# DLRM tower on one core: layer 2 of the head in fp32r with high and low parts, h1 split by ScalarE and VectorE, layer 1's bias moved into a free row

## The chip, the cores and the metric

The kernel runs on one core of a Trainium2 chip. The metric is the device time of one execution in microseconds (us), median over the runs.

## The reference

For each of 2048 samples 26 embedding rows of 128 values are looked up. Together with the dense vector they make 27 vectors; all 351 pairwise dot products, the dense vector and the dense vector once more go through three fully connected layers.

```python
e = jnp.stack([tbl_0[ids[:, 0]], ..., tbl_25[ids[:, 25]]], axis=1)
combined = jnp.concatenate([dense_features[:, None, :], e], axis=1)
interactions = jnp.einsum('bfd,bgd->bfg', combined, combined)
interactions_flat = interactions[:, iu0, iu1]          # upper triangle
z = jnp.concatenate([dense_features, interactions_flat], axis=1)
h = jnp.concatenate([z, r_dense_features], axis=1)     # 2048 x 607
h = jnp.maximum(h @ W_top1 + b_top1, 0.0)              # 512
h = jnp.maximum(h @ W_top2 + b_top2, 0.0)              # 256
y = h @ W_top3
```

## The kernel before

The batch is worked through in 8 turns of 256 samples (SPAN), numbered 0 to 7. Each turn has two halves of 128 samples, b = 0 and 1. Every engine has a program written out by hand; the engines meet at semaphores only. Turn 0 is written separately, since the tables are still being loaded and split then. Turns 1 to 7 are loops: TensorE's covers 1 to 7, those of VectorE and ScalarE cover 1 to 6, with turn 7 written behind them. After that comes a tail, the head of turn 7.

**Two ways to an embedding.** Ten small tables lie in SBUF as fp32r high and low parts. For each, VectorE compares the ids with row numbers and writes a one-hot matrix of 128 x 2048 (`make_onehot`, L470, three buffers). TensorE multiplies it with the high part (L318) and the low part (L319), 16 matmuls of 256 columns per table. ScalarE moves each result into `vecT` (`move_lookup`, L580). The other 16 tables are gathered from HBM by GpSimd, 32 indirect DMAs per turn (L291). TensorE turns their rows around in packs of four (`transpose`, L334), and ScalarE and VectorE move the packs (L593, L477).

**Pair products.** For each half, `gram(b)` on TensorE makes 128 small matmuls (L355), 64 into bank pair psT and 64 into psG. ScalarE copies two quarters of each to `gsb` (L602) and VectorE the other two (L451). SyncE then spreads `gsb` by 9 DMAs per half into `terms` (`spread`, L182), 128 rows that lie as layer 1 wants them. Table HEIGHT says how many rows each of the nine DMAs fills; its sum is 128.

**The head**, one turn behind the lookups. `high_terms` on ScalarE (L607) and `low_terms` on VectorE (L500) split `terms` into fp32r parts. `layer1(m, c)` for four chunks c of 128 hidden units is 12 fp32r matmuls each (L372, L373, L377) into bank c % 2 of psM. `relu1(m, c)` on ScalarE (L611) reads that bank, adds the bias `b1s` and writes fp32 `h1`; it raises `mlp_moved`, on which chunk c + 2 waits, since it writes the same bank. `layer2` (L384) is a plain fp32 matmul of `w2s` and `h1`, 8 per turn, each of which the trace shows as two instructions. It comes in pieces: two matmuls of chunk 0 (FIRST) between the transposes of packs 1 and 2, two more (SECOND) and all four of chunk 1 behind pack 3. `relu2`, `layer3` and `store_y` end it.

**Order of a turn on TensorE:** lookups 0 to 6, packs 0 and 1 of half 0, lookup 7, packs 2 and 3, lookups 8 and 9; layer 1 chunk 0; gram of half 0; layer 1 chunks 1, 2, 3; packs 0 and 1 of half 1; layer 2 FIRST; packs 2 and 3; layer 2 SECOND and chunk 1; gram of half 1; layer 3.

**Order of a turn on VectorE** (the loop of `one_turn`). The first of the three one-hot matrices of the next turn reuses the buffer of lookup 9, so it waits for the end of that lookup, and for its ids in the bank psI (`spread_ids`, L556):

```python
for u in range(HOTS, LOOKUPS - 1): make_onehot(turn, u)
low_terms(turn - 1, 0); low_terms(turn - 1, 1)
make_onehot(turn, LOOKUPS - 1)
if more:
    for u in range(HOTS): make_onehot(turn + 1, u)
gram(turn, 0)
for k in V_PACKS[1]: pack(turn, 1, k)
gram(turn, 1)
```

**Order on ScalarE after the lookups:** relu1 of chunk 0, gram of half 0, relu1 of chunks 1 to 3, packs 0 and 2 of half 1, relu2, gram of half 1, the store.

Of the kernel before, what the change touches and what calls it, by code (L numbers as in the profile page):

```python
# [30 lines left out]
ROWS = P // QUADS  # L31
# [6 lines left out]

HEIGHT = [2, 5, 8, 11, 14, 18, 20, 24, 26]
TRIPLES = len(HEIGHT)  # L40
OFFSET = [sum(HEIGHT[:t]) for t in range(TRIPLES)]
assert sum(HEIGHT) == P
COLS = 3
# [14 lines left out]

def build(nc, dense_t, gather_ids, lookup_ids, gather_tables, lookup_tables, w_terms, b1, w2, b2, w3, out):
    fp32, f32r, i32 = mybir.dt.float32, mybir.dt.float32r, mybir.dt.int32  # L60
    ACT = mybir.ActivationFunctionType
    ALU = mybir.AluOpType

    with ExitStack() as ctx:
        def sbuf(name, shape, dtype=fp32, stack=ctx):
            return stack.enter_context(nc.sbuf_tensor(name, shape, dtype))
# [4 lines left out]
        def sem(name):  # L71
            return ctx.enter_context(nc.semaphore(name))
# [5 lines left out]
        w1_low = sbuf("w1_low", [P, TERMS, HIDDEN1], f32r)  # L78
        h1 = sbuf("h1", [P, CHUNKS1, SPAN])
        terms_high = sbuf("terms_high", [P, 2, TERMS, P], f32r)  # L80
# [8 lines left out]
        terms = sbuf("terms", [P, 2, TERMS, P])  # L89
        y = sbuf("y", [1, SPAN])  # L90
        w2s = sbuf("w2s", [P, CHUNKS1, HIDDEN2])
        w3s = sbuf("w3s", [P, CHUNKS2])
        b1s = sbuf("b1s", [P, CHUNKS1])
        b2s = sbuf("b2s", [P, CHUNKS2])
# [5 lines left out]
        table_low = [sbuf(f"table_low{t}", [P, BLOCKS, D], f32r) for t in range(LOOKUPS)]  # L100
        onehot = [sbuf(f"onehot{n}", [P, BLOCKS, SPAN], f32r) for n in range(HOTS)]
        row_number = sbuf("row_number", [P, BLOCKS])

# [83 lines left out]
        def _(sp):  # L187
# [14 lines left out]
            def spread(turn, b, triples=TRIPLES):  # L202

                sp.wait_ge(scalar_gram, turn * 4 + 2 * b + 2)
                sp.wait_ge(vector_gram, turn * 4 + 2 * b + 2)
                for t in range(triples):
                    spread_triple(sp, b, t)
# [17 lines left out]
            load_ids(0, 4)  # L225
            sp.dma_start(w2s[:, :, :], w2.rearrange("(k p) n -> p k n", p=P)).then_inc(constants_in, 16)
            sp.dma_start(w3s[:, :], w3).then_inc(constants_in, 16)
            sp.dma_start(b1s[:, :], b1).then_inc(constants_in, 16)
            sp.dma_start(b2s[:, :], b2).then_inc(constants_in, 16)
# [67 lines left out]
        def _(pe):  # L297
# [62 lines left out]
            def layer1(m, c):  # L360
                if c == 0:
                    pe.wait_ge(high_ready, m * 2 + 2)

                    pe.wait_ge(mlp_moved, m * STEPS)
                    pe.wait_ge(item_low, ITEMS)
                    pe.wait_ge(constants_in, 16 * 4)
                elif c >= 2:
                    pe.wait_ge(mlp_moved, m * STEPS + c - 1)
                w = slice(c * P, (c + 1) * P)
                o = psM[:, c % 2, 0:SPAN]  # L370
                for j in range(TERMS):
                    pe.matmul(o, w1_high[:, j, w], terms_high[:, :, j, :], start=j == 0, stop=False)  # L372
                    pe.matmul(o, w1_low[:, j, w], terms_high[:, :, j, :], start=False, stop=False)  # L373
                if c == 0:
                    pe.wait_ge(low_ready, m * 2 + 2)
                for j in range(TERMS):
                    last = pe.matmul(o, w1_high[:, j, w], terms_low[:, :, j, :], start=False, stop=j == TERMS - 1)  # L377
                last.then_inc(mlp_ready, 1)

            def layer2(m, c, chunks):  # L380

                pe.wait_ge(mlp_moved, m * STEPS + max(chunks[-1] + 1, CHUNKS1 - 1 + c))
                for k in chunks:
                    last = pe.matmul(psM[:, c % 2, 0:SPAN], w2s[:, k, c * P:(c + 1) * P], h1[:, k, :],  # L384
                                     start=k == 0, stop=k == CHUNKS1 - 1)
                if chunks[-1] == CHUNKS1 - 1:
                    last.then_inc(mlp_ready, 1)
# [73 lines left out]
        def _(dve):  # L461
# [56 lines left out]
            for k in V_PACKS[1][1:]:  # L518
                pack(0, 1, k)
            make_onehot(1, 1)  # L520
            gram(0, 1, True)
            low_table(3)
            make_onehot(1, 2)

            def one_turn(turn, more):
                for u in range(HOTS, LOOKUPS - 1):
                    make_onehot(turn, u)
                low_terms(turn - 1, 0)
                low_terms(turn - 1, 1)
# [12 lines left out]
            low_terms(TURNS - 1, 0)  # L542
            low_terms(TURNS - 1, 1)

        @block.scalar
        def _(act):
# [62 lines left out]
            def relu1(m, c):  # L609
                act.wait_ge(mlp_ready, m * STEPS + c + 1)  # L610
                act.activation(h1[:, c, :], psM[:, c % 2, 0:SPAN], ACT.Relu, bias=b1s[:, c:c + 1])\  # L611
                   .then_inc(mlp_moved, 1)

# [5 lines left out]
            def store_y(m):  # L619
                act.wait_ge(mlp_ready, m * STEPS + STEPS)  # L620

                act.wait_ge(y_stored, m * 16 + 16)
                act.activation(y[:, :], psM[0:1, 0, 0:SPAN], ACT.Copy).then_inc(mlp_moved, 1)
                act.wait_ge(mlp_moved, m * STEPS + STEPS)
                act.dma_start(out[:, bass.ds(m * SPAN, SPAN)], y[:, :]).then_inc(y_stored, 16)

# [29 lines left out]
            raw_to_bank(2)  # L656
            act.wait_ge(constants_in, 16 * 4)
            gram(0, 0, True)
            for k in S_PACKS[1]:
                pack(0, 1, k)  # L660
            raw_to_bank(3)
            spread_ids(1, 2)
            gram(0, 1, True)
# [105 lines left out]
```

## Time and profile before

| | |
|---|---|
| median of 3 runs | 374.34 us (374.29 to 374.74) |
| profiled execution, its own time | 373.74 us |
| its span | 371.9 us |
| mean granted TensorE clock | 0.982 |
| TensorE busy (PE) | 343.0 us, 92% |
| VectorE busy (DVE) | 249.8 us, 67% |
| GpSimd busy (POOL) | 251.6 us, 68% |
| ScalarE busy (ACT) | 194.9 us, 52% |

One profiled execution was recorded by instruction. Busy is the time in which an engine has an instruction under way; for TensorE, whose matmuls overlap, the distance between two starts says more than the length of one. The granted clock is 1.00 at 2.4 GHz and 0.50 at 1.2 GHz.

### The profile page before, as it was taken

The page shows a single profiled execution, that of the slowest core. Times are in us where ns is not written, and L with a number is a line of the kernel's source. Part 1 is how long each engine was busy: PE and PEld are TensorE (multiplying, and loading weights), DVE is VectorE, ACT ScalarE, POOL GpSimd, SP SyncE. Part 2 cuts the span into 40 slices and gives each one's busy share as a digit, 9 for nine tenths or more (in the row PEclk, how much of TensorE's full clock was granted, in tenths as well). Part 3 has the DMA queues.
Part 4 walks back from the last instruction along what each step waited for, and adds up shares of the span by engine and source line. Part 5 has one row for each costly group of instructions (what it writes and reads, how often), then busy time and mean ns, then how long its engine had stood idle before and what let it go on. Part 6 is the DMA issues. An engine that isn't in the chain of part 4 may idle for free.

```text
span 371.9 us, 10104 instructions
## 1 busy us (share of the span) xinstructions
PE 343.0 (92%) x4128; PEld 325.1 (87%) x4128; DVE 249.8 (67%) x187; ACT 194.9 (52%) x345; POOL 251.6 (68%) x268
## 2 busy tenths in 40 slices
PE   0998775999999999999999999999999999999667
PEld 0897775999899998999899999999899999999565
DVE  3799586979279664969389645978398737933210
ACT  2589855474445653474446544474447444554322
POOL 2777778877777777777777777777777777771000
PEclk9999898999999999999999999999999999999969
DMA  6995413242233513342332523342333423221000
GB/s 241 393 365 145 115 55 108 62 121 82 78 90 94 148 57 101 96 125 80 89 89 86 141 65 96 99 139 60 106 99 93 111 66 102 59 63 39 10 15 0
DMA packets 22816, 38.89 MB, mean 105 GB/s; under 512 B 6921, under 2 KB 11665, under 8 KB 22801
## 3 DMA queue, kind: packets, MB, share of 16 engines
q1 hardware_dynamic: 14316, 21.24, 18.0%
q0 software_dynamic: 8192, 16.79, 16.6%
q10 hardware_dynamic: 292, 0.67, 0.5%
q8 instruction: 8, 0.13, 0.1%
q14 instruction: 8, 0.06, 0.1%
HBM read 35.52 MB, written 0.01 MB: 96 GB/s over the span
## 4 chain that ended last, share of the span: by engine, by line
PE 74%; POOL 7%; DVE 5%; ACT 4%; DMA 4%; issue 4%; SPq 2%; DVEq 0%; POOLq 0%
PE psT L318 16%; PE psT L319 15%; PE psT L355 8%; PE psG L355 8%; PE psM L384 7%; POOL rows L291 6%; PE psM L372 4%; PE psM L373 4%; PE psM L377 4%; PE psT L334 3%; PE psG L334 3%; DMA raw_table<-tbl 3%; DVE table_low L495 2%; PE psM L392 2%; POOL w_low L274 1%
## 5 line engine op out<-in xcount | busy, mean ns | idle before, releaser
L291 POOL DMA_INDIRECT rows<-tbl,idx x256 | 244.3, 954 | 84.0 <-issue 76.4
L470 DVE TENSOR_TENSOR onehot<-psI,row_number 128x2048 fp32r<-128x2048 f32 x80 | 178.5, 2284 | 35.5 <-ACT psI L556 22.6
L318 PE MATMUL psT<-onehot,table_high 128*128 128x256 f32 x608 | 150.4, 289 | 5.2 <-DVE table_low L495 3.9
L319 PE MATMUL psT<-onehot,table_low 128*128 128x256 f32 x608 | 147.9, 285 | 0.0
L318 PEld LDWEIGHTS psT<-onehot,table_high 128*128 128x128 f32 x608 | 117.3, 193 | 8.6 <-issue 7.4
L319 PEld LDWEIGHTS psT<-onehot,table_low 128*128 128x128 f32 x608 | 117.6, 193 | 0.0
L580 ACT ACTIVATE vecT<-psT 128x256 f32<-128x256 f32 x80 | 51.5, 644 | 63.3 <-PE psT L319 63.3
L451 DVE COPY gsb<-psT 27x432 f32<-27x432 f32 x32 | 19.4, 606 | 35.2 <-PE psT L355 34.7
L372 PE MATMUL psM<-terms_high,w_high 128*128 128x256 f32 x128 | 34.1, 298 | 6.5 <-ACT terms_high L607 6.5
L355 PEld LDWEIGHTS psT<-vecT 128*64 128x64 f32 x1024 | 32.5, 142 | 7.0 <-issue 5.0
L355 PE MATMUL psT<-vecT 128*64 128x54 f32 x1024 | 34.6, 228 | 3.3 <-ACT vecT L580 2.3
L556 ACT ACTIVATE psI<-ids 128x512 f32<-128x512 int32 x40 | 26.7, 668 | 13.4 <-DMA ids<-lookup_ids 11.5
L355 PE MATMUL psG<-vecT 128*64 128x54 f32 x1024 | 33.3, 223 | 0.0
L373 PE MATMUL psM<-terms_high,w_low 128*128 128x256 f32 x128 | 33.2, 290 | 0.0
L355 PEld LDWEIGHTS psG<-vecT 128*64 128x64 f32 x1024 | 31.9, 139 | 0.1
L372 PEld LDWEIGHTS psM<-terms_high,w_high 128*128 128x128 f32 x128 | 25.4, 199 | 7.4 <-ACT terms_high L607 7.0
L384 PE MATMUL psM<-h,w2s 128*128 128x256 f32 x128 | 30.2, 380 | 0.7 <-ACT h L611 0.7
L611 ACT ACTIVATE h<-psM,b1s 128x256 f32<-128x256 f32 x32 | 15.1, 473 | 26.8 <-PE psM L377 26.8
L602 ACT ACTIVATE gsb<-psT 27x432 f32<-27x432 f32 x32 | 16.7, 521 | 23.5 <-PE psT L355 23.3
L384 PEld LDWEIGHTS psM<-h,w2s 128*128 128x128 f32 x128 | 23.2, 190 | 3.3 <-ACT h L611 0.8
L373 PEld LDWEIGHTS psM<-terms_high,w_low 128*128 128x128 f32 x128 | 25.5, 199 | 0.0
L315 PE MATMUL psT<-onehot,raw_table 128*128 128x256 f32 x64 | 15.7, 412 | 9.4 <-DVE onehot L470 9.4
(34 smaller groups left out, 286.6 us busy)
## 6 DMA issues: line engine op xcount, KB each, us to landing
ids<-lookup_ids SPq DMA_DIRECT2D x40, 256.0 KB
raw_table<-tbl SPq DMA_DIRECT2D x9, 512.0 KB, 10.5
rows<-tbl,idx POOLq DMA_INDIRECT x256
raw_w<-w_terms SPq DMA_DIRECT2D x5, 256.0 KB, 12.5
terms<-dense_t SPq DMA_DIRECT2D x8, 128.0 KB, 2.5
terms<-gsb SPq DMA_DIRECT2D x15, 39.0 KB
terms<-gsb SPq DMA_DIRECT2D x15, 36.0 KB
raw_table<-tbl ACTq DMA_DIRECT2D x1, 512.0 KB, 6.5
```

The lines of the kernel that those rows point to most:

```text
L291: pool.indirect_dma_start(out=rows[b][:, s, :], out_offset=None, in_=table, in_offset=bass.IndirectOffsetOnAxis(ap=idx[:, 2 * turn + b, s: ...
L318: pe.matmul(o, table_high[u][:, k, :], hot, start=k == 0, stop=False)
L319: last = pe.matmul(o, table_low[u][:, k, :], hot, start=False, stop=k == BLOCKS - 1)
L334: last = pe.transpose(pack_bank(b, k)[:, s * P:(s + 1) * P], rows[b][:, k * PACK + s, :], ident[:, :])
L355: last = pe.matmul(gram_banks(r)[64 * t:64 * t + 64, h, g * 2 * VECTORS:(g + 1) * 2 * VECTORS], vecT[:, at:at + 2, :].rearrange("d s v -> ...
L372: pe.matmul(o, w1_high[:, j, w], terms_high[:, :, j, :], start=j == 0, stop=False)
L373: pe.matmul(o, w1_low[:, j, w], terms_high[:, :, j, :], start=False, stop=False)
L384: last = pe.matmul(psM[:, c % 2, 0:SPAN], w2s[:, k, c * P:(c + 1) * P], h1[:, k, :], start=k == 0, stop=k == CHUNKS1 - 1)
L451: return move(gsb[ROWS * b:ROWS * b + VECTORS, :, at:at + PAIRS].rearrange("f v (h g) -> f v h g", h=2), gram_banks(r)[ROWS * q:ROWS * q + ...
L470: dve.tensor_tensor(onehot[u % HOTS][:, :, :], psI[n][:, u % 2, :].unsqueeze(1).to_broadcast([P, BLOCKS, SPAN]), row_number[:, :].unsqueez ...
L556: act.activation(psI[q % 2][:, 0:n, :], ids[q % 2][:, 0:n, :], ACT.Copy).then_inc(ids_spread[q % 2], 1)
L580: act.activation(vecT[:, :, 1 + GATHERS + u], psT[:, u % 2, 0:SPAN], ACT.Copy)\
```

## The change

`h1` becomes two fp32r arrays. ScalarE's ReLU writes `h1_high` from the bank and raises a new semaphore; VectorE then reads the same bank, takes the maximum with 0, subtracts `h1_high` and writes `h1_low` (`low_h1`). Now this operation raises `mlp_moved`. Layer 2 is three fp32r matmuls for each fp32 one. W2 is split once in turn 0, the high part by ScalarE, the low part by VectorE, with one more wait of TensorE ahead of its loop. HEIGHT leaves two rows free; the first carries layer 1's bias in the weights, and VectorE sets that row of `terms` to 1 at the start, so that relu1 has no bias operand and the load of `b1` goes. `y` moves into an unused part of `gsb`, and the scratch for the descriptors of GpSimd's DMAs is 4096 instead of 8192 bytes per partition.

```diff
-HEIGHT = [2, 5, 8, 11, 14, 18, 20, 24, 26]
+HEIGHT = [2, 5, 8, 11, 14, 17, 20, 23, 26]
+BIAS_ROW = sum(HEIGHT)
...
+                if turn == b == 0:
+                    sp.wait_ge(bias_row_ready, 1)
...
-            sp.dma_start(w2s[:, :, :], w2.rearrange("(k p) n -> p k n", p=P)).then_inc(constants_in, 16)
+            sp.dma_start(raw_w2[:, :, :], w2.rearrange("(k p) n -> p k n", p=P)).then_inc(constants_in, 16)
             sp.dma_start(w3s[:, :], w3).then_inc(constants_in, 16)
-            sp.dma_start(b1s[:, :], b1).then_inc(constants_in, 16)
...
+                w = slice(c * P, (c + 1) * P)
+                o = psM[:, c % 2, 0:SPAN]
                 for k in chunks:
-                    last = pe.matmul(psM[:, c % 2, 0:SPAN], w2s[:, k, c * P:(c + 1) * P], h1[:, k, :],
-                                     start=k == 0, stop=k == CHUNKS1 - 1)
+                    pe.matmul(o, w2_high[:, k, w], h1_high[:, k, :], start=k == 0, stop=False)
+                    pe.matmul(o, w2_low[:, k, w], h1_high[:, k, :], start=False, stop=False)
+                    last = pe.matmul(o, w2_high[:, k, w], h1_low[:, k, :], start=False, stop=k == CHUNKS1 - 1)
...
+            pe.wait_ge(w2_low_ready, 1)
...
+            def low_h1(m, c, bank=None):
+
+                dve.wait_ge(h1_high_ready, m * CHUNKS1 + c + 1)
+                dve.scalar_tensor_tensor(h1_low[:, c, :], psM[:, c % 2, 0:SPAN] if bank is None else bank, 0.0,
+                                         h1_high[:, c, :].bitcast(fp32), ALU.max, ALU.subtract).then_inc(mlp_moved, 1)
...
+            dve.memset(terms[P - 32:P, :, 0:COLS, :], 1.0).then_inc(bias_row_ready, 1)
...
+            dve.wait_ge(w2_high_ready, 1)
+            dve.tensor_tensor(w2_low[:, :, :], raw_w2[:, :, :], w2_high[:, :, :].bitcast(fp32), ALU.subtract)\
+               .then_inc(w2_low_ready, 1)
             gram(0, 1, True)
...
+                low_h1(turn - 1, 0)
                 gram(turn, 0)
+                for c in range(1, CHUNKS1):
+                    low_h1(turn - 1, c)
                 for k in V_PACKS[1]:
                     pack(turn, 1, k)
...
+            for c in range(CHUNKS1):
+                low_h1(TURNS - 1, c)
...
-                act.activation(h1[:, c, :], psM[:, c % 2, 0:SPAN], ACT.Relu, bias=b1s[:, c:c + 1])\
-                   .then_inc(mlp_moved, 1)
+                act.activation(h1_high[:, c, :], psM[:, c % 2, 0:SPAN], ACT.Relu).then_inc(h1_high_ready, 1)
...
+            act.activation(w2_high[:, :, :], raw_w2[:, :, :], ACT.Copy).then_inc(w2_high_ready, 1)
             spread_ids(1, 2)
...
-    nc = bacc.Bacc("TRN2", target_bir_lowering=False, num_devices=1, dynamic_dma_scratch_size=8192)
+    nc = bacc.Bacc("TRN2", target_bir_lowering=False, num_devices=1, dynamic_dma_scratch_size=4096)
...
+    w_terms[BIAS_ROW, 0] = inputs["b_top1"]
```

VectorE's queue in the loop, from the one-hot matrices of the next turn to the first pack of half 1, before the change (brackets name the semaphore an instruction waits on):

```order
L470 TENSOR_TENSOR onehot0<-psI0,row_number 128x2048 [waits looked_up]
L469 REGISTER_ALU [waits ids_spread0]
L470 TENSOR_TENSOR onehot1<-psI0,row_number 128x2048 [waits looked_up]
L464 ISA
L469 REGISTER_ALU [waits ids_spread1]
L470 TENSOR_TENSOR onehot2<-psI1,row_number 128x2048 [waits looked_up]
L482 REGISTER_ALU
L484 ISA [waits spread_in0]
L451 COPY gsb<-psT 27x27x16 [waits gram_ready]
L451 COPY gsb<-psT 27x27x16
L484 REGISTER_ALU
L451 COPY gsb<-psG 27x27x16 [waits gram_ready]
```

The same stretch after the change, where L486, L467 and L522 are `make_onehot`, the gram's copy and `low_h1`:

```order
L486 TENSOR_TENSOR onehot2<-psI1,row_number 128x2048 [waits looked_up]
L521 ISA
L522 SCALAR_TENSOR_TENSOR h1_low<-psM,h1_high 128x256 [waits h1_high_ready]
L498 REGISTER_ALU
L500 ISA [waits spread_in0]
L467 COPY gsb<-psT 27x27x16 [waits gram_ready]
L467 COPY gsb<-psT 27x27x16
L500 REGISTER_ALU
L467 COPY gsb<-psG 27x27x16 [waits gram_ready]
L467 COPY gsb<-psG 27x27x16
L521 REGISTER_ALU
L522 SCALAR_TENSOR_TENSOR h1_low<-psM,h1_high 128x256 [waits h1_high_ready]
```

One `low_h1` (chunk 0) now stands behind the three one-hot matrices, and the other three stand behind the four copies of the gram.

TensorE's queue after the change, from the end of layer 1's chunk 1 to chunk 2, where L384, L385 and L389 are layer 1's high-high, low-high and high-low matmuls:

```order
L389 MATMUL psM<-terms_low,w1_high 128x256 x4
L380 REGISTER_ALU
L384 MATMUL psM<-terms_high,w1_high 128x256 [waits mlp_moved]
L385 MATMUL psM<-terms_high,w1_low 128x256
L384 MATMUL psM<-terms_high,w1_high 128x256
```

These instructions and their wait stand as before; what raises `mlp_moved` for them is no longer ScalarE but VectorE.

## Rows read from the trace of the kernel before

**Rows 1.** The page's busy times: us, share of the span, instructions
```profile
PE 343.0 (92%) x4128; PEld 325.1 (87%) x4128; DVE 249.8 (67%) x187; ACT 194.9 (52%) x345; POOL 251.6 (68%) x268
```

**Rows 2.** Windows, one turn: length, busy us per engine, clock, DMA share, GB/s
```profile
185.30:226.25 40.95, 40.95 (x518) 39.26 (x518) 29.64 (x22) 21.67 (x40) 30.96 (x33) 1.00 0.35 99
```

**Rows 3.** Timeline of TensorE in turn 4: start, length in us, line, operation
```profile
214.13 0.28 PE L372 MATMUL psM<-terms_high,w_high 128*128 128x256 f32 x1
...
215.57 0.28 PE L372 MATMUL psM<-terms_high,w_high 128*128 128x256 f32 x1
...
217.88 1.03 PE L384 MATMUL psM<-h,w2s 128*128 128x256 f32 x4
218.75 1.04 PE L334 MATMUL psT<-ident,rows 128*128 128x128 f32 x8
219.62 2.76 PE L384 MATMUL psM<-h,w2s 128*128 128x256 f32 x12
```

**Rows 4.** Timeline of VectorE in turn 4; brackets: idle before and its releaser
```profile
207.90 6.69 DVE L470 TENSOR_TENSOR onehot<-psI,row_number 128x2048 fp32r<-128x2048 f32 x3 [2.82 <-ACT psI L556]
214.62 1.22 DVE L451 COPY gsb<-psT 27x432 f32<-27x432 f32 x2
215.87 1.22 DVE L451 COPY gsb<-psG 27x432 f32<-27x432 f32 x2
```

**Rows 5.** Timeline of ScalarE in turn 4
```profile
207.17 0.60 ACT L556 ACTIVATE psI<-ids 128x512 f32<-128x512 int32 x1 [0.60 <-DMA ids<-lookup_ids]
...
208.83 0.47 ACT L611 ACTIVATE h<-psM,b1s 128x256 f32<-128x256 f32 x1 [0.49 <-PE psM L377]
```

**Rows 6.** Groups by line and form: busy us, mean ns, idle before
```profile
L495 DVE TENSOR_TENSOR table_low<-psM,table_high 128x1024 fp32r<-128x1024 f32 x10 | 12.2, 1219 | 6.9 <-ACT psM L572 6.9
...
L500 DVE TENSOR_TENSOR terms_low<-terms,terms_high 128x512 fp32r<-128x512 f32 x16 | 10.4, 687 | 5.4 <-ACT terms_high L607 5.4
```

**Rows 7.** Timelines of VectorE and TensorE in turn 0, a handoff between them
```profile
51.67 0.71 DVE L477 COPY vecT<-psT 128x512 f32<-128x512 f32 x1
...
52.62 2.08 PE L355 MATMUL psT<-vecT 128*64 128x54 f32 x64 [0.99 <-DVE vecT L477]
```

**Rows 8.** The chain that ended last: the gram of half 0, turns 2, 4, 6
```profile
126.90 2.01 PE psT L355 x64
...
208.79 2.01 PE psT L355 x64
...
290.69 2.01 PE psT L355 x64
```

**Rows 9.** Timeline of VectorE: its first gram copies in turns 2 and 6
```profile
132.81 1.22 DVE L451 COPY gsb<-psT 27x432 f32<-27x432 f32 x2
...
296.78 1.23 DVE L451 COPY gsb<-psT 27x432 f32<-27x432 f32 x2
```

**Rows 10.** Timelines of VectorE and TensorE in turn 1
```profile
91.07 1.22 DVE L451 COPY gsb<-psT 27x432 f32<-27x432 f32 x2
...
96.30 0.65 PE L334 MATMUL psT<-ident,rows 128*128 128x128 f32 x4 [0.80 <-DMA rows<-tbl,idx]
96.78 2.75 PE L384 MATMUL psM<-h,w2s 128*128 128x256 f32 x12
```

**Rows 11.** Timeline of TensorE in the tail
```profile
365.10 3.69 PE L384 MATMUL psM<-h,w2s 128*128 128x256 f32 x16 [0.66 <-ACT h L611]
```

**Rows 12.** Timeline of VectorE in turn 0
```profile
55.67 1.23 DVE L451 COPY gsb<-psT 27x432 f32<-27x432 f32 x2 [1.11 <-PE psT L355]
```

**Rows 13.** Timeline of GpSimd: the last of turn 1's gathers, one of 256
```profile
92.49 0.94 POOL L291 DMA_INDIRECT rows<-tbl,idx  x1 [0.30 <-issue]
```

**Rows 14.** Windows of turn 0: columns as in rows 2
```profile
40.00:43.00 3.00, 0.85 (x8) 0.65 (x6) 0.00 (x0) 3.00 (x7) 2.17 (x3) 1.00 0.20 55
43.00:47.00 4.00, 3.90 (x81) 3.93 (x82) 3.14 (x2) 2.18 (x3) 3.01 (x4) 0.57 0.46 116
49.00:53.00 4.00, 2.19 (x28) 1.77 (x28) 3.96 (x6) 3.03 (x5) 2.93 (x5) 1.00 0.14 40
```

More of the change, by code:

```diff
@@ L36 @@
 PLACE_SAMPLE = [64 * (p // 64) + 32 * (p % 2) + p % 64 // 2 for p in range(P)]
-HEIGHT = [2, 5, 8, 11, 14, 18, 20, 24, 26]
+HEIGHT = [2, 5, 8, 11, 14, 17, 20, 23, 26]
 TRIPLES = len(HEIGHT)
 OFFSET = [sum(HEIGHT[:t]) for t in range(TRIPLES)]
-assert sum(HEIGHT) == P
+BIAS_ROW = sum(HEIGHT)
+assert BIAS_ROW < P
 COLS = 3
@@ L56, with build @@
 SPLIT_AT = [SPLIT_ORDER.index(n) for n in range(ITEMS)]
-def build(nc, dense_t, gather_ids, lookup_ids, gather_tables, lookup_tables, w_terms, b1, w2, b2, w3, out):
+def build(nc, dense_t, gather_ids, lookup_ids, gather_tables, lookup_tables, w_terms, w2, b2, w3, out):
     fp32, f32r, i32 = mybir.dt.float32, mybir.dt.float32r, mybir.dt.int32
@@ L78, in build @@
         w1_low = sbuf("w1_low", [P, TERMS, HIDDEN1], f32r)
-        h1 = sbuf("h1", [P, CHUNKS1, SPAN])
+        h1_high = sbuf("h1_high", [P, CHUNKS1, SPAN], f32r)
+        h1_low = sbuf("h1_low", [P, CHUNKS1, SPAN], f32r)
         terms_high = sbuf("terms_high", [P, 2, TERMS, P], f32r)
@@ L89, in build @@
         terms = sbuf("terms", [P, 2, TERMS, P])
-        y = sbuf("y", [1, SPAN])
-        w2s = sbuf("w2s", [P, CHUNKS1, HIDDEN2])
+        w2_high = sbuf("w2_high", [P, CHUNKS1, HIDDEN2], f32r)
+        with ExitStack() as early:
+            raw_w2 = sbuf("raw_w2", [P, CHUNKS1, HIDDEN2], stack=early)
+        w2_low = sbuf("w2_low", [P, CHUNKS1, HIDDEN2], f32r)
         w3s = sbuf("w3s", [P, CHUNKS2])
-        b1s = sbuf("b1s", [P, CHUNKS1])
         b2s = sbuf("b2s", [P, CHUNKS2])
@@ L101, in build @@
         onehot = [sbuf(f"onehot{n}", [P, BLOCKS, SPAN], f32r) for n in range(HOTS)]
+        y = gsb[3 * ROWS:3 * ROWS + 1, 0:2, :].rearrange("o v s -> o (v s)")
         row_number = sbuf("row_number", [P, BLOCKS])
@@ L136, in build @@
         low_ready = sem("low_ready")
+        bias_row_ready = sem("bias_row_ready")
+        w2_high_ready = sem("w2_high_ready")
+        w2_low_ready = sem("w2_low_ready")
+        h1_high_ready = sem("h1_high_ready")
         mlp_ready = sem("mlp_ready")
@@ L365, in layer1 @@
                     pe.wait_ge(item_low, ITEMS)
-                    pe.wait_ge(constants_in, 16 * 4)
+                    pe.wait_ge(constants_in, 16 * 3)
                 elif c >= 2:
@@ L622, in store_y @@
                 act.wait_ge(y_stored, m * 16 + 16)
-                act.activation(y[:, :], psM[0:1, 0, 0:SPAN], ACT.Copy).then_inc(mlp_moved, 1)
+                act.activation(y, psM[0:1, 0, 0:SPAN], ACT.Copy).then_inc(mlp_moved, 1)
                 act.wait_ge(mlp_moved, m * STEPS + STEPS)
-                act.dma_start(out[:, bass.ds(m * SPAN, SPAN)], y[:, :]).then_inc(y_stored, 16)
+                act.dma_start(out[:, bass.ds(m * SPAN, SPAN)], y).then_inc(y_stored, 16)
             act.sem_inc(y_stored, 16)
@@ L656, in _ @@
             raw_to_bank(2)
-            act.wait_ge(constants_in, 16 * 4)
+            act.wait_ge(constants_in, 16 * 3)
             gram(0, 0, True)
@@ L761 @@
           give("w_terms", w_terms),
-          give("b1", np.asarray(inputs["b_top1"]).reshape(CHUNKS1, P).T),
           give("w2", inputs["W_top2"]),
```

## The prediction

> **What bounds the kernel now.** I read the page's busy times first: TensorE is busy 92% of the span [rows 1]. The windows of single turns then say that from turn 2 on it never pauses: in turn 4 it is busy 40.95 of 40.95 us at clock 1.00 [rows 2], and the six turns from 103.4 us on all take 40.94 to 40.96. The chain of waits agrees; it runs over TensorE alone through them. So each microsecond taken from TensorE's queue there comes off the time, and each new wait of TensorE is added to it. GpSimd is next: a gather every 0.94 + 0.30 us [rows 13], 32 in a turn, 39.9 us. VectorE is busy 29.64 us of a turn [rows 2], which looks like plenty of room, but an average says nothing of where it is late. So I laid the timelines of the three engines beside each other at the place where the change hooks in.
>
> There the reader is to see this. Chunk 2 of layer 1 starts at 214.13 and chunk 3 at 215.57 [rows 3]. Relu1 of chunk 0 is done at 208.83 + 0.47 = 209.30, so ScalarE frees the bank 4.8 us early [rows 5]. VectorE makes the next turn's three one-hot matrices from 207.90 to 214.59 and only then starts its gram copies, at 214.62, 3.8 us after the 64 matmuls they read (208.79 + 2.01) [rows 4, 8]. This lateness costs nothing now. The change puts `low_h1` of chunk 0 behind these matrices and that of chunk 1 behind the copies, and makes TensorE wait for both.
>
> **The change part by part.**
>
> *Layer 2's matmuls.* Four fp32 instructions (two matmuls) take 218.75 - 217.88 = 0.87 us, 0.2175 each [rows 3]. A turn has 16: 3.48 us. An fp32r matmul of the same 128x256 shape, each with its own weights, takes 0.12 us from start to start: 12 in 215.57 - 214.13 = 1.44 [rows 3]. A turn will have 24: 2.88 us. Saved: 0.60 us per turn.
> By the Trainium skill ("FP8 and Floating Point Precision", TensorE Precision Notes) true FP32 is four passes through the array; if only passes counted, 24 single ones against 32 would save a quarter of 3.48, 0.87 us, and the sum would be 2 us lower over the turns. The trace agrees for fp32 but has each single fp32r matmul at 0.12, not 0.109.
>
> *The new operation on VectorE.* The trace has no 128x256 form. Two-operand operations take 687 ns for 512 columns and 1219 ns for 1024 (the latter from a bank) [rows 6], so 1.04 ns a column and 0.155 fixed: 0.42 us for 256, my estimate. The bounds are 0.27 (the column part alone) and 0.69 (the row for 512).
>
> *Handoff from VectorE to TensorE.* 51.67 + 0.71 = 52.38 to 52.62, 0.24 us [rows 7]; ScalarE's in the tail is 0.15 (relu1 ends at 364.95, TensorE starts at 365.10 [rows 11]). I take 0.20.
>
> *The wait of chunks 2 and 3 of layer 1.* In turn 4, in TensorE's time of before: `low_h1` of chunk 0 runs 214.62 to 215.04, so chunk 2 starts at 215.24 instead of 214.13, 1.11 us late. The four copies follow (2.47 us, 214.62 to 217.09 before [rows 4]), to 217.51; `low_h1` of chunk 1 ends at 217.93; chunk 3 starts at 218.13 instead of 215.57. Everything behind it is **2.56 us late**. Queued behind it on TensorE are the packs of half 1, layer 2 and the gram of half 1, hence the next turn's lookups. How late VectorE is varies: from the gram's start to the first copy it is 5.91 us in turn 2, 5.83 in turn 4 and 6.09 in turn 6 [rows 8, 9]; over turns 2 to 6 the mean is 5.92, 0.09 above turn 4. So 2.65 - 0.60 = +2.05 us per turn, for five turns **+10.3 us**. The shift doesn't feed on itself: the next three matrices start from the end of lookup 9 and from ids that follow TensorE too (0.60 us of waiting for their DMA [rows 5]).
>
> *Behind chunk 3* I see no further wait. `low_h1` of chunk 2 follows at once; that of chunk 3 ends about 1.1 us after chunk 3's matmuls (0.20 to ScalarE, 0.47, then 0.42), when pack 1, which VectorE moves next, has just been transposed (packs 0 and 1 take 219.62 - 218.75 = 0.87, as 2 and 3 do there [rows 3]). Pack 3 needs that bank 0.4 us after pack 2, with 0.1 us to spare, since FIRST shrinks from 0.87 to 0.72. If it is late, it costs 0.1 to 0.2 per turn.
>
> *Turn 1* has its last gathers late: TensorE waits 0.80 us for rows [rows 10]. Chunk 3 starts at 91.07 + 0.42 + 2.47 + 0.42 + 0.20 = 94.58; then 1.44, packs 0.87, FIRST 0.72, packs 0.87: the rest of layer 2 starts at 98.48 instead of 96.78, +1.70. The wait for rows is gone inside it. The rest of layer 2 has 18 instead of 12 instructions, 2.16 against 2.6: -0.43. **+1.3 us.**
>
> *Turn 7* has no matrices ahead of `low_h1`, which then ends well before chunk 2 needs it. Only the saving is left: **-0.6 us**.
>
> *Tail.* Layer 2 waits for chunk 3's relu1 [rows 11], and now for `low_h1` too: +0.42 and 0.08 for one more handoff; its matmuls save 0.60. **-0.1 us.**
>
> *Costed at nothing.* The split of W2 on VectorE (1.22, as for 1024 columns [rows 6]) falls into 1.11 us of idle time ahead of the copies of turn 0's second gram [rows 12]; it pushes them by 0.1, and the copies from psG wait for TensorE again. Without that cover it would cost 1.2 once. ScalarE's part lies in a wait for a one-hot matrix. The memset of the bias row lies ahead of the first ids. Relu1 without a bias operand is off the path but in the tail. The missing `b1` load frees SyncE's queue at a time when nobody waits for it, and two triples lose one row each. GpSimd has more room than before, as a turn grows to 43 us.
>
> **Sum:** 1.3 + 10.3 - 0.6 - 0.1 = +10.9 us on the profiled execution's 373.74, so 384.6. The median of the runs shown is 0.6 above that execution: 374.34 + 10.9 = **385.2 us**.
>
> **Rivals.**
>
> *Clock.* TensorE, which never paused, now pauses 1.1 us, works 1.4 and pauses 1.5 in each of turns 1 to 6. In turn 0 it was idle for over 2 us of 40 to 43, and from 43 to 47 the granted clock was 0.57 [rows 14]; 4 us at that level lose 1.7 to 2 us. Six turns of that are +12, 397 us. Against it stands 49 to 53, where it was busy 2.19 of 4.00 us in pieces and kept 1.00 [rows 14]; the new stretch has 1.44 in 4.0, between the two.
> The Trainium skill ("TensorE: Matmul & The Clock Gate", What's actually happening) says that the throttled state is the default and activity releases it, which speaks for this rival; turn 0 agrees.
>
> *Faster.* If VectorE were on time, only the matmuls would count: -0.43 in turn 1, six times -0.60, -0.1 in the tail: 370.2 us. It decides at 213.5 us in turn 4: the matrices would have to be done by then for `low_h1` to make 214.13. They take 6.69, so they would have to start at 206.8, but they wait for lookup 9, which ends at 207.2; and chunk 1's part would still stand behind 2.47 us of copies. This speaks clearly against it.
>
> *The halved scratch.* The last gather of turn 1 is issued at 92.49 + 0.94 = 93.43, and TensorE gets its rows at 96.30 [rows 10, 13], so landing takes at most 2.9 us. If the smaller scratch held one gather at a time, a turn would take 32 times some 3.8 us, and the whole over 900 us. At one gather per 1.25 us and over 2 us to land, two to three are on their way at once now, so half of that room should still hold more than one; nearly excluded.
>
> **How the numbers follow.** Forecast 0.83, clock 0.11, faster 0.04, the wait and the saving cancelling 0.01, scratch 0.01. Low end: `low_h1` at 0.27 takes 0.3 per turn in six turns and 0.15 in the tail, an earlier start of the matrices up to 0.5 in five: 381, with a little beyond, 380.8. High end: `low_h1` at 0.69 adds 0.54 per turn, 3.5 in all, 388.7, and one lapse of the clock 2 more: 391. The range leaves out the fast case and most of the clock case. About 0.2% (0.75 us) is what a measurement of this kernel can tell from no change.
>
> **What would show it.** In the profile after: TensorE idle before chunk 2 (1.1 us) and chunk 3 (about 1.5) of layer 1 in turns 1 to 6, released by VectorE, about 15 us in all; turns of 43.0 us, turn 7 of 40.35; `low_h1` at 0.42; layer 2's matmuls 0.12 apart; the clock at 1.00 in the turns. If turns are 40.4 with no wait there, the reading of VectorE's queue is wrong. If they are 45, look at the clock.

## The result and the profile after

The changed kernel takes 385.06 us (median of 4 runs, 384.85 to 385.97) against 374.54 for the kernel before in the same comparison. The ratio is 1.0275, 95% interval 1.0247 to 1.0303: slower by 10.5 us.

The busy times say little of it. TensorE is busy 342.4 us, about as before [rows 1], in a span of 383.5 instead of 371.9. The chain that ended last has the four instructions of layer 3 once in each turn, which makes a good stamp for the turns. The columns are start, length in us, engine, bank and line:

```profile
104.88 0.95 PE psM L407 x4
...
147.74 0.95 PE psM L407 x4
...
190.77 0.95 PE psM L407 x4
...
233.66 0.95 PE psM L407 x4
...
276.42 0.95 PE psM L407 x4
...
319.22 0.95 PE psM L407 x4
```

Turns 2 to 6 take (319.22 - 104.88) / 5 = 42.87 us; they took 40.95 [rows 2]. The windows of one such turn and of turn 7 in the profile after (length, then busy us of TensorE, its weight loads, VectorE, ScalarE and GpSimd; granted clock, DMA share, GB/s):

```profile
190.77:233.66 42.89, 40.83 (x525) 39.34 (x526) 31.18 (x26) 21.14 (x40) 32.67 (x34) 1.00 0.35 95
319.22:359.58 40.36, 40.36 (x526) 39.27 (x526) 24.68 (x23) 19.65 (x37) 13.60 (x15) 1.00 0.14 38
```

In turn 4 TensorE has 2.06 us without work, at full clock. In turn 7, whose VectorE queue has no one-hot matrices for a next turn, it has none, and the turn is 0.59 shorter than before. The timelines of turn 4 show the place. TensorE after (the bracket is the idle time ahead and what ended it):

```profile
219.10 0.64 PE L389 MATMUL psM<-terms_low,w_high 128*128 128x256 f32 x4
220.53 0.39 PE L384 MATMUL psM<-terms_high,w_high 128*128 128x256 f32 x1 [0.79 <-DVE h_low L522]
...
223.50 0.38 PE L384 MATMUL psM<-terms_high,w_high 128*128 128x256 f32 x1 [1.27 <-DVE h_low L522]
...
225.02 1.04 PE L346 MATMUL psT<-ident,rows 128*128 128x128 f32 x8
```

VectorE after, in the same stretch:

```profile
213.46 6.69 DVE L486 TENSOR_TENSOR onehot<-psI,row_number 128x2048 fp32r<-128x2048 f32 x3 [2.91 <-ACT psI L588]
220.06 0.41 DVE L522 SCALAR_TENSOR_TENSOR h_low<-psM,h_high 128x256 fp32r<-128x256 f32 x1
220.51 1.22 DVE L467 COPY gsb<-psT 27x432 f32<-27x432 f32 x2
221.76 1.22 DVE L467 COPY gsb<-psG 27x432 f32<-27x432 f32 x2
223.01 0.76 DVE L522 SCALAR_TENSOR_TENSOR h_low<-psM,h_high 128x256 fp32r<-128x256 f32 x2
```

ScalarE, for its part, has written `h1_high` of chunk 0 long before, at 214.28 + 0.38:

```profile
214.28 0.38 ACT L643 ACTIVATE h_high<-psM 128x256 fp32r<-128x256 f32 x1 [0.39 <-PE psM L389]
```

Read together: from the matrices on, each of VectorE's operations begins when the one ahead of it ends, so VectorE waits for nobody. It is TensorE that waits, for operations that stand in the queue behind work of other sorts. Chunk 1's matmuls are through for their bank at 219.58 (four of them from 219.10, 0.12 apart), so chunk 2 is 0.95 us late and chunk 3, due at 221.02, 2.48. That is what [rows 3, 4] gave beforehand as 1.11 and 2.56.

The waits of the whole trace, for TensorE by that operation (us in total, times, longest):

```profile
PE psM L384 <- DVE h_low L522: 12.3, 12, 1.3
```

Twelve waits are two in each of turns 1 to 6. The groups by line of the new operation and of relu1 (busy us, mean ns | idle before):

```profile
L522 DVE SCALAR_TENSOR_TENSOR h_low<-psM,h_high 128x256 fp32r<-128x256 f32 x32 | 13.0, 420 | 25.3 <-ACT h_high L643 25.1
...
L643 ACT ACTIVATE h_high<-psM 128x256 fp32r<-128x256 f32 x32 | 12.3, 384 | 44.5 <-PE psM L389 44.5
```

The span's 11.6 us split into +1.5 for all up to layer 3 of turn 1 (it starts at 104.88 instead of 103.41), +9.6 in turns 2 to 6, -0.6 in turn 7 and **+1.1 in the tail**, which had been forecast at -0.1.

### The profile page after: what moved, and what is told of

Read it like the earlier page. It is cut to its first block, busy times and chain, and to the rows that moved or that the text cites. A ratio compares the mean times of both kernels' runs of the same rounds, so it can differ in the third digit from the quotient of the medians.

```text
span 383.5 us, 10291 instructions
## 1 busy us (share of the span) xinstructions
PE 342.4 (89%) x4192; PEld 326.5 (85%) x4192; DVE 264.3 (69%) x221; ACT 192.6 (50%) x346; POOL 252.1 (66%) x268
## 3 DMA queue, kind: packets, MB, share of 16 engines
q0 software_dynamic: 8192, 16.79, 16.5%
## 4 chain that ended last, share of the span: by engine, by line
PE 54%; issue 17%; DVE 16%; DMA 6%; ACT 5%; SPq 1%; DVEq 1%
PE psT L330 9%; PE psT L331 9%; DVE onehot L486 8%; PE psT L367 6%; PE psG L367 5%; DMA ids<-lookup_ids 5%; PE psT L327 4%; DVE gsb L467 4%; PE psT L346 3%; PE psM L384 3%; PE psM L389 2%; PE psM L385 2%; PE psM L398 2%; PE psM L399 2%; PE psM L400 2%
## 5 line engine op out<-in xcount | busy, mean ns | idle before, releaser
L486 DVE TENSOR_TENSOR onehot<-psI,row_number 128x2048 fp32r<-128x2048 f32 x80 | 178.5, 2282 | 35.2 <-ACT psI L588 21.5
L384 PE MATMUL psM<-terms_high,w_high 128*128 128x256 f32 x128 | 35.3, 307 | 19.6 <-DVE h_low L522 12.3
L384 PEld LDWEIGHTS psM<-terms_high,w_high 128*128 128x128 f32 x128 | 25.4, 198 | 23.0 <-DVE h_low L522 14.8
L467 DVE COPY gsb<-psT 27x432 f32<-27x432 f32 x32 | 19.4, 606 | 25.8 <-PE psT L367 25.3
L367 PE MATMUL psT<-vecT 128*64 128x54 f32 x1024 | 33.2, 223 | 3.4 <-ACT vecT L612 2.2
L367 PEld LDWEIGHTS psT<-vecT 128*64 128x64 f32 x1024 | 31.2, 138 | 5.6 <-issue 2.4
L643 ACT ACTIVATE h_high<-psM 128x256 fp32r<-128x256 f32 x32 | 12.3, 384 | 44.5 <-PE psM L389 44.5
L385 PE MATMUL psM<-terms_high,w_low 128*128 128x256 f32 x128 | 33.1, 290 | 0.0
L588 ACT ACTIVATE psI<-ids 128x512 f32<-128x512 int32 x40 | 26.7, 668 | 11.6 <-DMA ids<-lookup_ids 10.7
L522 DVE SCALAR_TENSOR_TENSOR h_low<-psM,h_high 128x256 fp32r<-128x256 f32 x32 | 13.0, 420 | 25.3 <-ACT h_high L643 25.1
L385 PEld LDWEIGHTS psM<-terms_high,w_low 128*128 128x128 f32 x128 | 25.4, 199 | 0.0
L327 PE MATMUL psT<-onehot,raw_table 128*128 128x256 f32 x64 | 16.8, 432 | 9.3 <-DVE onehot L486 9.3
L327 PEld LDWEIGHTS psT<-onehot,raw_table 128*128 128x128 f32 x64 | 14.0, 221 | 11.7 <-issue 9.3
```

The costliest lines, as they stand in the source:

```text
L327: last = pe.matmul(o, raw_table[u][:, k, :], hot.bitcast(fp32), start=k == 0, stop=k == BLOCKS - 1)
L367: last = pe.matmul(gram_banks(r)[64 * t:64 * t + 64, h, g * 2 * VECTORS:(g + 1) * 2 * VECTORS], vecT[:, at:at + 2, :].rearrange("d s v -> ...
L467: return move(gsb[ROWS * b:ROWS * b + VECTORS, :, at:at + PAIRS].rearrange("f v (h g) -> f v h g", h=2), gram_banks(r)[ROWS * q:ROWS * q + ...
L486: dve.tensor_tensor(onehot[u % HOTS][:, :, :], psI[n][:, u % 2, :].unsqueeze(1).to_broadcast([P, BLOCKS, SPAN]), row_number[:, :].unsqueez ...
L588: act.activation(psI[q % 2][:, 0:n, :], ids[q % 2][:, 0:n, :], ACT.Copy).then_inc(ids_spread[q % 2], 1)
```

## The experiments

Twelve kernels were run. Each ratio is to the kernel before, run beside it on the same chip; where two kernels did not run side by side, a difference under 1 us is not read. Where such a pair is set against each other, the difference is taken from the two ratios. The windows, timelines and stamps of a kernel are those of one execution. A first set asks what the loss in the turns is.

**The queue of VectorE rearranged** (`e3_interleaved`). Nothing is left out; each operation stands about where its input is ready. `rs` picks the copies from psT (0) or psG (1).

```diff
                 if more:
-                    for u in range(HOTS):
-                        make_onehot(turn + 1, u)
+                    make_onehot(turn + 1, 0)
                 low_h1(turn - 1, 0)
-                gram(turn, 0)
-                for c in range(1, CHUNKS1):
-                    low_h1(turn - 1, c)
+                gram(turn, 0, rs=[0])
+                if more:
+                    make_onehot(turn + 1, 1)
+                low_h1(turn - 1, 1)
+                gram(turn, 0, rs=[1])
+                low_h1(turn - 1, 2)
+                low_h1(turn - 1, 3)
                 for k in V_PACKS[1]:
                     pack(turn, 1, k)
+                if more:
+                    make_onehot(turn + 1, 2)
                 gram(turn, 1)
```

> The changed kernel with VectorE's queue in a turn rearranged: first matrix of the next turn, low_h1 of chunk 0, the gram's copies from psT, second matrix, low_h1 of chunk 1, the copies from psG, low_h1 of chunks 2 and 3, packs 1 and 3, third matrix, gram of half 1. The same operations, none left out. Theory (the loss is how late VectorE's queue is): TensorE finds every bank free, the turns fall from 42.9 to 40.4 us, and only the tail's loss stays: 371.6 us. Rival (the loss is the additional operation and its handoff, or the clock after pauses): at least 380 us, turns near 42.9.

Measured: 371.79 us, ratio 0.9921 (0.989 to 0.9953). The windows of its turns 3 and 4 (columns as above):

```profile
144.58:185.24 40.66, 40.42 (x526) 39.29 (x526) 31.34 (x26) 21.02 (x40) 30.89 (x33) 1.00 0.38 98
185.24:225.58 40.34, 40.34 (x525) 39.25 (x526) 31.34 (x26) 21.11 (x40) 30.50 (x33) 1.00 0.37 98
```

VectorE in turn 4 there:

```profile
209.90 0.41 DVE L522 SCALAR_TENSOR_TENSOR h_low<-psM,h_high 128x256 fp32r<-128x256 f32 x1
210.77 1.22 DVE L467 COPY gsb<-psT 27x432 f32<-27x432 f32 x2 [0.45 <-PE psT L367]
212.03 2.29 DVE L486 TENSOR_TENSOR onehot<-psI,row_number 128x2048 fp32r<-128x2048 f32 x1
214.67 0.42 DVE L522 SCALAR_TENSOR_TENSOR h_low<-psM,h_high 128x256 fp32r<-128x256 f32 x1 [0.35 <-ACT h_high L648]
```

Now VectorE waits for its inputs, and TensorE has no pause in turn 4 and 0.24 us without work in turn 3, with about the same VectorE work in a turn (31.3 us here, 31.2 in the changed kernel). So the order was the loss, not the operation. This version is 2.5 us (0.8%) under the kernel before, but that is not all that the matmuls save. In turn 1 TensorE reaches the last gathered rows 0.43 us earlier and gets them 1.03 us later than before, at 97.33 instead of 96.30 [rows 10], so that it waits 2.26 us instead of 0.80 and layer 3 starts at 104.00 instead of 103.41:

```profile
97.33 0.65 PE L346 MATMUL psT<-ident,rows 128*128 128x128 f32 x4 [2.26 <-DMA rows<-tbl,idx]
```

GpSimd starts the last of these gathers at 94.62, 0.88 us later than in the kernel before; why is open. Its piece of the chain before is

```profile
93.74 2.43 DMA rows<-tbl,idx
```

**The new operation left out** (`e4_no_low_h1`): relu1 raises `mlp_moved`, and the third matmul takes `w2_high` times `h1_high` once more.

```diff
-    last = pe.matmul(o, w2_high[:, k, w], h1_low[:, k, :], start=False, stop=k == CHUNKS1 - 1)
+    last = pe.matmul(o, w2_high[:, k, w], h1_high[:, k, :], start=False, stop=k == CHUNKS1 - 1)
...
-    act.activation(h1_high[:, c, :], psM[:, c % 2, 0:SPAN], ACT.Relu).then_inc(h1_high_ready, 1)
+    act.activation(h1_high[:, c, :], psM[:, c % 2, 0:SPAN], ACT.Relu).then_inc(mlp_moved, 1)
```

> The changed kernel without low_h1: relu1 raises mlp_moved itself, and the third matmul of layer 2 reads h1_high again, so the low part of h1 is left out of the result. Theory: TensorE's queue is as long as in the changed kernel and has no new wait; turns of 40.4 us, 371.1 us in all. Rival (fp32r matmuls of layer 2 save less than the 0.60 us per turn reckoned): 374 us or more, turns at 40.9.

Measured: 371.69 us, ratio 0.9917 (0.9888 to 0.9947). Layer 3 stands at 104.05 in turn 1 and 306.79 in turn 6: turns of 40.55, the last four 40.43. Leaving the operation out brings no more than placing it well.

**The new operation alone** (`e5_fp32_with_low_h1`): the kernel before, layer 2 in fp32.

```diff
+            def read_bank(m, c):
+                dve.wait_ge(h1_ready, m * CHUNKS1 + c + 1)
+                dve.scalar_tensor_tensor(spare[:, c, :], psM[:, c % 2, 0:SPAN], 0.0,
+                                         h1[:, c, :], ALU.max, ALU.subtract).then_inc(mlp_moved, 1)
...
+                read_bank(turn - 1, 0)
                 gram(turn, 0)
+                for c in range(1, CHUNKS1):
+                    read_bank(turn - 1, c)
```

> The kernel before with layer 2 in fp32 as it was and the new VectorE operation alone, at the places where the change has it: it reads the bank and h1, writes a spare array, and raises mlp_moved (scratch of 4096). Theory: the lateness of chunk 3 without the saving: about 2.5 us for each of turns 2 to 6, 1.9 in turn 1, 0 in turn 7, 0.5 in the tail: 389.5 us, turns of 43.5. Rival (the waits come from the fp32r form of layer 2, not from the operation's place): near 374.5 us.

Measured: 388.04 us, ratio 1.034 (1.029 to 1.0389); turns of (324.17 - 105.65) / 5 = 43.70, so 2.75 above the kernel before, where about 2.5 was expected. The loss is there without any fp32r in layer 2. The total came out 1.5 under the expectation, while the execution with these turns is the slowest of its four, 390.91.

**Chunk 1's part ahead of the copies** (`e2_low1_before_gram`).

```diff
                 low_h1(turn - 1, 0)
+                low_h1(turn - 1, 1)
                 gram(turn, 0)
-                for c in range(1, CHUNKS1):
+                for c in range(2, CHUNKS1):
                     low_h1(turn - 1, c)
```

> The changed kernel with low_h1 of chunk 1 moved ahead of the gram's copies, right behind that of chunk 0. Theory (the last wait counts, and it holds the copies): chunk 3 is late only by what chunk 2 is, about 1.0 us, less 0.6 for the matmuls: turns of 41.4 us, 376.7 us in all. Rival (each wait costs its own share, so one of two removed gives half back): about 379 to 381 us.

Measured: 377.15 us, ratio 1.0076 (1.0051 to 1.0101), turns of (310.94 - 103.81) / 5 = 41.43. One move takes 1.44 us off each turn (42.87 to 41.43), of the 2.52 that lie between the changed kernel and turns without such waits (40.35). In all that is about 7.5 of the 10.5 us by the two ratios.

**Chunk 0's part early** (`e1_low0_early`), which should have changed nothing.

```diff
                 if more:
-                    for u in range(HOTS):
-                        make_onehot(turn + 1, u)
+                    make_onehot(turn + 1, 0)
                 low_h1(turn - 1, 0)
+                if more:
+                    for u in range(1, HOTS):
+                        make_onehot(turn + 1, u)
```

> The changed kernel with low_h1 of chunk 0 moved ahead of the second matrix; all else as in the change. Theory (only the last wait counts): chunk 2 starts on time, but chunk 3 waits as long in all, since the copies end when they did: 385.0 us, turns of 42.9. Rival (the waits add up): 1.0 us less in each of six turns, about 379 us.

Measured: 393.78 us, ratio 1.0499 (1.046 to 1.0537). Both were wrong, by 9 and 15 us. Its TensorE in turn 4 has one pause, not two:

```profile
227.47 0.39 PE L384 MATMUL psM<-terms_high,w_high 128*128 128x256 f32 x1 [1.86 <-DVE h_low L522]
```

and its windows around that pause are

```profile
224.00:228.00 4.00, 2.14 (x18) 1.94 (x17) 3.63 (x7) 0.77 (x2) 3.09 (x4) 1.00 0.19 49
228.00:232.00 4.00, 4.00 (x23) 4.00 (x23) 0.86 (x2) 1.11 (x2) 3.09 (x4) 0.57 0.30 77
```

against those of the changed kernel around its two pauses:

```profile
218.00:222.00 4.00, 3.21 (x29) 2.96 (x24) 3.92 (x5) 1.43 (x3) 3.09 (x4) 1.00 0.23 65
222.00:226.00 4.00, 2.73 (x23) 2.53 (x23) 2.09 (x5) 1.11 (x3) 3.09 (x4) 1.00 0.20 55
```

After the single pause the granted clock falls to the 1.2 GHz level for over 3 us (0.57 on average over these 4), and the matmuls behind it start 0.21 apart instead of 0.12. The stretches around the pauses of turns 2, 3, 5 and 6 show it too, at 0.81 to 0.83 over 9 or 10 us each; their pauses are 2.24, 2.50, 2.17 and 2.40 us. Turns are (328.20 - 106.07) / 5 = 44.43 us. This is the clock rival of the prediction. The changed kernel has almost as much idle time in these turns, 1.9 to 2.2 us each, but in two parts with 1.7 us of work between them (220.53 to 222.23), and keeps 1.00. By the Trainium skill ("TensorE: Matmul & The Clock Gate", What's actually happening) activity releases the throttle; the two pairs of windows agree in direction.

That the two parts are the reason is not shown. The length of a single pause does not decide it: in turn 1, waiting for gathered rows, TensorE pauses once for 2.26 us in e3, 2.10 in e4 and 2.60 in e6, and the granted clock stays at 1.00 behind all three, though three pauses of e1 are shorter than 2.26.

**The single pause shortened** (`e11_low1_before_psG`): as e1, with chunk 1's part between the two pairs of copies.

```diff
-                gram(turn, 0)
-                for c in range(1, CHUNKS1):
-                    low_h1(turn - 1, c)
+                gram(turn, 0, rs=[0])
+                low_h1(turn - 1, 1)
+                gram(turn, 0, rs=[1])
+                low_h1(turn - 1, 2)
+                low_h1(turn - 1, 3)
```

> As e1_low0_early, but low_h1 of chunk 1 stands between the gram's copies from psT and those from psG. That shortens the one pause of TensorE ahead of chunk 3 from 1.9 to about 0.6 us. Theory (in e1 the clock fell because TensorE's pause was a single long one): the clock stays at 1.00 in the turns, turns of about 41.3 us, 376.5 us in all. Rival (low_h1 of chunk 0 ahead of the second matrix is what harms): above 382 us, or the clock falls again.

Measured: 379.04 us, ratio 1.0112 (1.0065 to 1.0159), clock 1.00 in turns 2 to 6, turns of (313.30 - 104.44) / 5 = 41.77. So early placement of chunk 0's part is not what harms, and the clock stays up when the pause is shorter. It is no test of two parts against one, since the idle time is less in all. The size was off by 2.5 us. The pause is 0.90 us in turn 4 and up to 1.24 instead of 0.6, since the matrices end where they did and I had subtracted from e1's pause of one turn.

A second set asks for the tail and for what was costed at nothing.

**The scratch alone** (`e7_scratch_4096`): `dynamic_dma_scratch_size=4096` in the kernel before.

> The kernel before with the scratch at 4096 bytes alone. Theory: no difference, 374.5 us. Rival (gathers wait for room): GpSimd's distance between gathers above 1.25 us and a time above 375.3.

Measured: 374.05 us, ratio 0.9986 (0.9969 to 1.0003). No difference.

**The bias row alone** (`e6_bias_row_alone`).

```diff
-HEIGHT = [2, 5, 8, 11, 14, 18, 20, 24, 26]
+HEIGHT = [2, 5, 8, 11, 14, 17, 20, 23, 26]
...
+            dve.memset(terms[P - 32:P, :, 0:COLS, :], 1.0).then_inc(bias_row_ready, 1)
...
-                act.activation(h1[:, c, :], psM[:, c % 2, 0:SPAN], ACT.Relu, bias=b1s[:, c:c + 1])\
+                act.activation(h1[:, c, :], psM[:, c % 2, 0:SPAN], ACT.Relu)\
```

> The kernel before with the bias row alone: heights 17 and 23 instead of 18 and 24, the row set to 1, relu1 without a bias operand, no load of b1. Theory (the spreading DMAs of 17 and 23 rows land later in the tail, where TensorE waits for them): the last landing is some 0.9 us later and the first matmuls of the tail lose 0.2 more to the clock: 375.4 us, turns unchanged at 40.95. By the Trainium skill (DMA: Bandwidth & Descriptors, Why a DMA increments its semaphore by 16 and not by 1) the number of engines is the largest divisor up to 16, hence 1 for 17 and 23 rows, 9 and 12 for 18 and 24; the theory goes by it. Rival (the late landing in the trace was chance): 374.4 us.

Measured: 375.16 us, ratio 1.0029 (1.0005 to 1.0053): slower by 0.7 us against a scatter that hardly lets it be told. The chain of waits shows it better. In the tail nine DMAs spread the last half, five issued by SyncE and four by ScalarE. When the last has landed, ScalarE makes the high part (0.64 us) and TensorE starts. The piece below runs from SyncE's last issue to that landing, in the kernel before, in the bias row alone, and in the changed kernel:

```profile
353.47 2.35 DMA terms<-gsb
```

```profile
353.73 3.19 DMA terms<-gsb
```

```profile
363.91 3.21 DMA terms<-gsb
```

By the Trainium skill ("DMA: Bandwidth & Descriptors", Why a DMA increments its semaphore by 16 and not by 1) a DMA runs on as many engines as the largest divisor up to 16 of its outermost size, on the lowest-numbered ones. By it 18 and 24 rows would get 9 and 12 engines, 17 and 23 one, and the same one. Four more kernels vary rows and order. In e8 and e12:

```diff
-HEIGHT = [2, 5, 8, 11, 14, 17, 20, 23, 26]
+HEIGHT = [2, 5, 8, 11, 14, 18, 20, 23, 26]
```

In e9 the eighth is 24 and the sixth stays 17. In e10 and e12 ScalarE issues its four in another order:

```diff
-                    for t in range(SP_TRIPLES, TRIPLES):
+                    for t in (7, 5, 6, 8):
```

> The changed kernel with 18 rows in the sixth spreading DMA instead of 17 (the free rows are then one). Theory of the row counts: one of two transfers on a single engine is left; in the tail they share it, so the landing comes some 0.4 us earlier: 384.6 us. Rival (row counts don't matter): 385.1 us and the same landing.

> e3_interleaved with spreading DMAs of 17 and 24 rows (e3: 17 and 23). Theory (the DMA of 23 rows alone carries the late landing, which stayed when 17 became 18): the last landing of the tail takes 2.4 us in the trace instead of 3.3, and the time is about 0.9 us shorter: 370.9 us. Rival (17 rows do the same harm): landing near 3.0, 371.5 us or more.

> e3_interleaved with ScalarE issuing the DMA of 23 rows first of its four in the tail. Theory (it is slow in itself, and issued third it ends last): issued 1.5 us earlier it is done when the others are; landing near 2.4 us, about 370.9 us. Rival (the engine that it shares with the others delays whatever is issued last): landing stays at 3.2, 371.7 us.

> e10_interleaved_23_first with 18 rows instead of 17, so that the DMA of 23 rows, issued first of ScalarE's four in the tail, has nothing of 17 rows queued behind it. Theory (transfers of 17 and 23 rows queue on one engine, and the last to end sets the landing: 23 third, or 17 behind 23, is late; 23 first and alone is not): landing of 2.3 to 2.5 us in the trace. Rival (23 rows are slow wherever they are issued): landing stays at 3.1. The time is of little use here, since the tail's clock comes back 3 to 6 us after TensorE's start: 371 to 373 us by either.

| kernel | rows, order on ScalarE's queue | landing, us | time, us | ratio to before (95%) |
|---|---|---|---|---|
| before, e5, e7 | 18, 20, 24, 26 | 2.35, 2.36, 2.35 | | |
| changed, e3, e6 | 17, 20, 23, 26 | 3.21, 3.30, 3.19 | | |
| e8 | 18, 20, 23, 26 | 3.15 | 384.74 | 1.0277 (1.025 to 1.0303) |
| e9 | 17, 20, 24, 26 | 2.29 | 372.58 | 0.9936 (0.9908 to 0.9965) |
| e10 | 23, 17, 20, 26 | 3.12 | 372.80 | 0.9943 (0.9917 to 0.997) |
| e12 | 23, 18, 20, 26 | 2.31 | 371.21 | 0.9908 (0.9873 to 0.9944) |

e8's expectation failed: 18 instead of 17 changed next to nothing, the 23 rows alone being late. e9's landing came as expected, its time did not (372.58 us instead of 370.9). e10's theory failed, and its rival had the landing right (3.2 expected): issuing the 23 rows first does not help. e8 and e10 together suggested that what counts is the last transfer to end on one shared engine, the 23 rows issued third, or the 17 behind them. e12 was made to tell that apart, and its landing is back at 2.31:

```profile
352.06 2.31 DMA terms<-gsb
```

Row counts and order decide the landing, then, as far as one trace of each kernel tells. The six variants fit that rule of the Trainium skill together with a queue on the shared engine; the number of engines and that queue were not read from a trace.

The times of e9, e10, e12 and e3 overlap, though, and the traces show two reasons. One lies in turn 1. There TensorE waits for the last gathered rows for 3.32 us in e9, 3.48 in e10 and 2.96 in e12, against 2.26 in e3, and in these three the clock falls behind it. In e9 (a line of the timeline and the window behind it):

```profile
97.54 0.65 PE L346 MATMUL psT<-ident,rows 128*128 128x128 f32 x4 [3.32 <-DMA rows<-tbl,idx]
...
98.00:102.00 4.00, 4.00 (x28) 3.77 (x28) 2.89 (x2) 0.80 (x2) 3.09 (x4) 0.57 0.53 141
```

Layer 3 of turn 1 starts at 105.68 in e9, 105.53 in e10 and 105.35 in e12, against 104.00 in e3: 1.4 to 1.7 us lost that have nothing to do with the landing.

The other reason is in the tail. The clock is at 0.50 when TensorE starts there, and comes back 4.4 us after its start in the kernel before, 5.5 in the changed one, 3.8 in e3, 6.1 in e9. In e9 TensorE works longer at half speed, so that from layer 3 of turn 6 to the end it takes 63.6 us, as e3 does (63.7), though its landing is 1.0 shorter.

## Why the prediction was right, and where it was not

- **What bounds the kernel, and where VectorE is late:** right. TensorE's queue set the time, and the operation that frees a bank stood behind three matrices and four copies. e3, e2 and e5 each show it.
- **Size of the new operation:** 0.42 us estimated, 420 ns measured.
- **Handoff:** 0.20 taken, 0.06 found for chunk 2 (220.06 + 0.41 to 220.53) and 0.07 to 0.11 for chunk 3 (223.01 plus 0.42 for one operation, or plus half of the 0.76 for the two, to 223.50), below both rows used.
- **Lateness of chunk 3:** 2.65 us forecast, and 1.92 + 0.60 = 2.52 measured. Per turn +1.92 instead of +2.05, 9.6 for five turns instead of 10.3: the handoff is the larger part of that.
- **Matmuls:** 0.60 us per turn forecast, 0.59 measured in turn 7, with 0.12 between starts. By the count of passes of the Trainium skill's page that the prediction names it would have been 0.87; the measurement decides.
- **Turn 1:** +1.3 forecast, +1.5 measured, and this agreement is in part luck. The 1.5 hold all up to layer 3 of turn 1, turn 0 included, and that stretch differs between kernels with the same order: in e8, which differs from the changed kernel by one row count only, layer 3 of turn 1 starts at 103.69, +0.3.
- **Tail: this step failed.** "-0.1 us" was forecast and +1.1 came. The step that failed is the sentence "two triples lose one row each", costed at nothing. I counted rows as bytes; the trace of before could not show how 17 or 23 rows travel, and the Trainium skill's rule cited above for the bias row, which says it, was not used. The landing is 0.86 later. The clock came back 1.1 us later after TensorE's start, which costs about half of that and differs from kernel to kernel. Of the terms that the prediction did have, the wait ahead of layer 2 grew by 0.36 (1.02 instead of 0.66, +0.50 forecast), and layer 2 to the end is 0.55 shorter (-0.60 forecast).
- **Rivals.** The clock rival had 0.11. The changed kernel kept 1.00 in turns 2 to 6 and at its pauses in turn 1, but e1 shows that the mechanism is real and near: with only chunk 0's part moved, and one pause instead of two, it costs 8.4 us more by the two ratios. The faster case needed VectorE on time; e3 puts it on time and gives 371.8 where 370.2 was reckoned. Scratch: no effect, as said. The gather at 92.49 that [rows 13] calls the last of turn 1 is the last but one. The last starts at 93.74 and its rows land 2.43 us after that start, so that about two were on their way at once; the argument stands.

The total, 385.2 against 385.06, is closer than its parts, and that is luck. The parts measured in the two executions sum to +11.6, 0.7 more than the +10.9 forecast: -0.7 in turns 2 to 6, +0.2 in turn 1, +1.2 in the tail. The medians differ by 10.5 only, as the execution shown of the kernel before is 0.8 us below its median (373.74 against 374.54) and that of the changed kernel 0.2 above (385.27 against 385.06).

## What to carry to other kernels

Before a wait is handed to another engine, look at what stands ahead of it in that engine's queue at that moment, not at the engine's busy share: VectorE was 67% busy and 3.8 us late. When a queue is to take new work, place each piece where its input is ready, in the gaps, and put work with slack (here the next turn's third matrix) behind it; that turned a loss of 10.5 us into a gain of 2.5. Two short pauses of TensorE can be cheaper than one of about the same sum (385.06 against 393.78 us here), though what decides it is not shown. Look at the row counts and the order of the DMAs on the critical path: 18, 20, 24 and 26 rows landed 0.9 us earlier than 17, 20, 23 and 26.

## What the runs showed of the hardware

- One pause of 1.86 to 2.50 us ahead of chunk 3 of layer 1 was followed by a fall of the granted clock to the 1.2 GHz level, in each of turns 2 to 6 of e1; pauses of 0.79 and 1.27 us, 1.7 us of work apart, were not. In turn 1, ahead of the last gathered rows, single pauses of 2.10 (e4), 2.26 (e3) and 2.60 us (e6) were not followed by a fall, and those of 2.96 (e12), 3.32 (e9) and 3.48 us (e10) were.
- A DMA of 23 rows of 1536 bytes beside eight others made the last landing 0.8 to 1.0 us later than one of 24 rows, unless it was issued first with no DMA of 17 rows behind it.
- relu1 without a bias operand takes 383 ns (e6) instead of 473 (before), the mean of 32 each.
- The time from TensorE's start in the tail to the clock's return was 3.8 us in e3, 4.4 in the kernel before, 6.0 in e7 (whose instructions in the tail are those of the kernel before) and 6.1 in e9, enough to hide a gain of 0.9.
